# A graph network in one program: scatters in two halves and two lanes, and transposed count tiles kept in DRAM

## The chip, the cores and the metric

The kernel runs on one core of one Trainium2 chip. The time is device microseconds of one execution. Three runs of the kernel before took 4745.54 to 4747.76 us, with a median of 4747.6.

## The reference, cut to what matters

A graph has 6250 nodes with 128 features (float32) and 206,250 directed edges, sorted by `dst`. Four layers are applied, each as `x = x + f(relu(layernorm(x)))`:

```python
# layer 0: attention over the edges, softmax for each receiving node
e = sum(Q[dst] * K[src]) * scale
w = exp(e - segment_max(e, dst)[dst])
attn = segment_sum(w * V[src], dst) / segment_sum(w, dst);  out = h + attn @ Wo
# layer 1: sums of neighbours and of edge features
neigh = segment_sum(h[src] + edge_feat, dst);  out = leaky((2h + neigh) @ W1 + b1) @ W2 + b2
# layer 2: sums in the other direction, two batchnorms
agg = segment_sum(h[dst], src);  out = relu(bn(relu(bn(((1 + eps) h + agg) @ w1 + b1)) @ w2 + b2))
# layer 3: weighted sums
out = segment_sum(h[src] * edge_weight, dst)
```

## The kernel before, in words

The kernel works with dense matrices of edges. `HI` = 49 tiles of 128 nodes cover all nodes. For each of 49 tiles of receivers there is a count tile of 128 x 6272 numbers in float16 (1568 KB), which says how often each sender is joined to each receiver. A table of the same shape in float32 (`c.dense_weights`, 49 tiles of 3136 KB, rows 8192 numbers apart) holds the summed edge weights for the last layer. `gnn_program` is a list of stages. Each stage is a block: all engines run their own part, and a barrier ends it, so a stage lasts until its last engine is through.

- **setup_stage** loads the edges as 128 rows of `ROW` = 1612 (partition p holds the edges 1612 p and on), packs them and works out `c.place`, the address of each edge in the dense table.
- **count_stage** ("build") makes the count tiles: VectorE makes one-hot matrices, TensorE multiplies them (line 679), ScalarE evacuates (line 714) and SyncE stores the tiles (line 560). GpSimd meanwhile clears the dense table with 49 stores from a tile of zeros (line 94; three in flight, `c.zeroed`) and one pad, waits for all of them, and then starts on the scatters.
- **scatter_weights** is called by GpSimd in nearly every stage. One scatter (line 403) is an indirect DMA that adds one column of 128 edge weights to the dense table. Its 128 addresses must differ, and those of the scatters in flight too; since the edges are sorted by receiver, columns from far apart are taken. `PIECES` = 4 lanes have a semaphore each, and a scatter waits for the one before it on its lane, which is the fourth before it. `SHARES` says how many of the 1612 each stage issues: 180 in the build, 643 in attention, 390 in layer 1's dense block ("in"), 240 in layer 2's ("out"), the rest in 22 small stages, from 4 to 14 each.
- **attention_stage** goes through 49 tiles of receivers with 13 chunks of four sender tiles each. For each chunk TensorE makes scores (line 1100), turns the exponentials (line 1110) and sums (line 1121). VectorE adds the mask and takes maxima (line 1183), and multiplies the turned exponentials by the counts (line 1201). ScalarE takes exponentials (line 1165) and, after the last four chunks, makes the mask of the tile after the next in four parts (line 1153) out of a *transposed* count tile. SyncE, for tile t, waits until the masks of tile t - 2 are used, issues the transposed load into `c.mask_tiles` (line 1081), waits for the weighing of tile t - 2, issues the plain load into `c.count_tiles` (line 1085), waits for the division of tile t - 2 and stores its rows (line 1089). Each buffer is double.
- **dense_in_stage** (layer 1) multiplies count tiles, loaded plainly by SyncE (line 786), by the features in three bfloat16 parts (line 808), and adds the edge features, loaded by ScalarE's queue (line 796), with one-hot matrices (lines 815 and 841).
- **dense_out_stage** (layer 2) needs the counts the other way round. SyncE loads 343 pieces of 128 x 896 numbers with a transposing DMA (line 875) into a ring of 14; TensorE multiplies each by seven blocks (line 887); VectorE takes the sums out of PSUM (line 900).
- **dense_weighted_stage** (layer 3) waits until all scatters have landed (line 419), then loads the 49 tiles of the dense table on two queues and multiplies them (line 441).
- The stages named `general` handle graphs that the dense form can't hold. They run once through a loop here, since `c.good` is one.

## Time and profile before

| what | us |
|---|---|
| median of three runs | 4747.6 |
| the profiled execution's own time | 4743.46 |
| its span, first to last instruction | 4741.7 |
| TensorE busy with matmuls in the span | 3689.5 |
| GpSimd busy | 2620.0 |
| VectorE busy | 2265.8 |
| ScalarE busy | 1142.6 |

Busy time is the union of an engine's instructions; what an engine issues, waits or branches is not counted. The mean granted clock of TensorE was 0.905 of full speed. The kernel moved 881 MB by DMA, 186 GB/s in the mean. Times of a stage below run from the span's start, and stages are told apart by their barriers: build 44 to 993, attention 1062 to 2425, layer 1's dense block 2588 to 3383, layer 2's 3512 to 3999, the last one 4153 to 4711.

### The profile page before, as it was taken

How to read it: one execution, taken by the hardware profiler on the slowest of the kernel's cores; microseconds unless marked ns; L12 is line 12 of the kernel's file. 1: busy time of each engine (PE TensorE's matmuls, PEld its weight loads, DVE VectorE, ACT ScalarE, POOL GpSimd, SP SyncE). 2: the span in 40 equal slices, each digit the busy share in tenths (PEclk: the TensorE clock that was granted, in tenths of full speed). 3: DMA queues.
4: the chain of work that ended last, by engine and by line, in shares of the span. 5: the costliest groups of instructions: out<-in, count | busy, mean ns of one | idle time of the engine just before them, and what ended most of it. 6: DMA issues, size and time to landing. Idle time of an engine off the chain costs nothing. (4 is left out here: it accounts for less than half of the span.)

```text
span 4741.7 us, 65780 instructions
## 1 busy us (share of the span) xinstructions
PE 3689.5 (78%) x25023; PEld 2827.1 (60%) x25023; DVE 2265.8 (48%) x6910; ACT 1142.6 (24%) x1394; POOL 2620.0 (55%) x1712
## 2 busy tenths in 40 slices
PE   4777740027999999999953999999738897289997
PEld 3555530014777777777742878788524453189997
DVE  7999970034666666666635656555441102400000
ACT  2555530014545555455513000000120000200000
POOL 2000148867887878788316888788378884600000
PEclk8999975558999999999976999999879998689998
DMA  7999952239676776767633999999459996277774
GB/s 283 406 407 403 401 174 0 0 62 200 116 134 113 130 121 119 132 112 133 118 102 79 254 246 250 252 244 253 99 86 167 166 167 111 24 320 293 292 296 165
DMA packets 1212083, 881.10 MB, mean 186 GB/s; under 512 B 870135, under 2 KB 1156570, under 8 KB 1186427
## 3 DMA queue, kind: packets, MB, share of 16 engines
q1 hardware_dynamic: 696098, 507.18, 38.3%
q0 software_dynamic: 259984, 163.39, 19.8%
q10 hardware_dynamic: 255688, 206.33, 14.1%
q8 instruction: 201, 3.29, 0.3%
q14 instruction: 112, 0.91, 0.1%
HBM read 445.68 MB, written 273.68 MB: 152 GB/s over the span
## 5 line engine op out<-in xcount | busy, mean ns | idle before, releaser
L403 POOL DMA_INDIRECT dense_weights<-edge_w,place x1612 | 2527.7, 1568 | 716.6 <-issue 438.1
L1201 DVE TENSOR_TENSOR arena<-ps,arena 128x512 f32<-128x512 f32 (+1 forms) x637 | 420.5, 660 | 474.2 <-PE ps L1110 471.5
L1100 PE MATMUL ps<-arena 128*128 128x512 f32 (+1 forms) x1274 | 613.3, 571 | 38.0 <-DVE maxima L1183 36.8
L1121 PE MATMUL ps<-arena 128*128 128x129 f32 x4802 | 632.6, 275 | 0.3 <-DVE arena L1201 0.3
L441 PE MATMUL ps<-arena 128*128 128x128 f32 x4802 | 538.7, 276 | 58.9 <-DMA arena<-dense_weights 58.9
L1121 PEld LDWEIGHTS ps<-arena 128*128 128x128 f32 x4802 | 582.4, 191 | 1.6 <-issue 0.5
L441 PEld LDWEIGHTS ps<-arena 128*128 128x128 f32 x4802 | 538.5, 193 | 59.1 <-DMA arena<-dense_weights 59.1
L679 PE MATMUL ps<-arena 128*128 128x294 f16 (+5 forms) x2744 | 442.6, 299 | 152.9 <-DVE arena L613 151.6
L841 DVE TENSOR_SCALAR arena<-node_numbers,feature_keys 128x128 f32<-128x128 f32 x1764 | 395.2, 317 | 253.7 <-PE ps L815 247.4
L887 PE MATMUL ps<-arena 128*128 128x384 bf16 x2401 | 425.8, 333 | 115.7 <-DMA arena<-edge_counts 89.6
L679 PEld LDWEIGHTS ps<-arena 128*128 128x128 f16 x2744 | 316.9, 144 | 278.3 <-issue 131.1
L1110 PEld LDWEIGHTS ps<-ident,arena 128*128 128x128 f32 x2401 | 298.6, 141 | 279.8 <-issue 261.0
L613 DVE TENSOR_SCALAR arena<-arena 128x392 f16<-128x392 f16 (+3 forms) x1960 | 460.1, 311 | 0.0
L1165 ACT ACTIVATE arena<-arena,shift 128x512 f32<-128x512 f32 (+1 forms) x637 | 393.1, 683 | 254.3 <-DVE shift L1190 254.3
L808 PE MATMUL ps<-arena 128*128 128x384 bf16 x2401 | 400.3, 327 | 69.6 <-DMA arena<-edge_counts 69.6
L1183 DVE CUSTOM_DVE_ANT_0 arena<-ps,arena 128x512 f32<-128x512 f32 (+1 forms) x637 | 413.6, 650 | 58.0 <-ACT arena L1153 54.2
L887 PEld LDWEIGHTS ps<-arena 128*128 128x128 f16 x2401 | 227.1, 99 | 314.2 <-DMA arena<-edge_counts 140.2
L1153 ACT ACTIVATE arena<-arena,far_col 128x1536 bf16<-128x1536 f16 x196 | 311.2, 1590 | 416.4 <-DMA arena<-edge_counts 383.0
L815 PEld LDWEIGHTS ps<-arena 128*128 128x128 f32 x3528 | 400.3, 192 | 3.2
L815 PE MATMUL ps<-arena 128*128 128x128 f32 x3528 | 401.8, 275 | 0.0
L714 ACT ACTIVATE arena<-ps 128x784 f16<-128x784 f32 x392 | 322.9, 824 | 271.6 <-PE ps L679 268.8
L320 PE MATMUL ps<-ident,arena 128*128 128x128 f32 x350 | 61.3, 331 | 416.7 <-PEq L75 412.6
(245 smaller groups left out, 1982.7 us busy)
## 6 DMA issues: line engine op xcount, KB each, us to landing
dense_weights<-arena POOLq DMA_DIRECT2D x49, 3136.0 KB, 36.8
arena<-edge_counts SPq DMA_DIRECT2D x98, 1568.0 KB
arena<-in_edge_attr_dram ACTq DMA_DIRECT2D x196, 576.0 KB
arena<-dense_weights SPq DMA_DIRECT2D x25, 3136.0 KB
edge_counts<-arena SPq DMA_DIRECT2D x49, 1568.0 KB, 11.1
arena<-dense_weights ACTq DMA_DIRECT2D x24, 3136.0 KB
dense_weights<-edge_w,place POOLq DMA_INDIRECT x1612
h_table<-arena SPq DMA_DIRECT2D x16, 640.0 KB
```

Source lines behind the costliest of these rows:

```text
L403: nc.gpsimd.indirect_dma_start(c.dense_weights[:, :], bass.IndirectOffsetOnAxis(ap=c.place[:, j:j + 1], axis=0), c.weight[:, j:j + 1], Non ...
L441: last = nc.tensor.matmul(c.psum[t % 2][:, 0:D], ring[t % depth][:, h * P:(h + 1) * P], rows3[:, h, :], start=(h == 0), stop=(h == HI - 1))
L613: nc.vector.tensor_scalar(hot[n % HOT][:, 0:HI * WIDTH[k]], pattern[:, start_of[k]:start_of[k + 1]], hi_keys[:, q, k, b:b + 1], None, ALU. ...
L679: last = nc.tensor.matmul(banks[b % 3][:, d0:d1, 0:HI], low, spread[:, d0 - FIRST_D[k]:d1 - FIRST_D[k], :], start=(k == opens[e]), stop=(k ...
L808: last = nc.tensor.matmul(dense[:, 0:3 * D], count_tiles[t % 2][:, h, :], c.h_parts[:, h, :, :], start=(h == 0), stop=(h == HI - 1))
L815: last = nc.tensor.matmul(feats[:, 0:D], hots[m % HOT_F], loads[k // part][:, k % part, :], start=(k == 0), stop=(k == FEATURE_SLOTS - 1)) ...
L841: nc.vector.tensor_scalar(hots[m % HOT_F], c.node_f[:, :], c.feature_keys[:, col:col + 1], None, ALU.is_equal).then_inc(hot_ready, 1)
L887: last = nc.tensor.matmul(c.psum[k % 8][:, 0:3 * D], ring[n % depth][:, q, :], c.h_parts[:, t, :, :], start=(t == 0), stop=(t == HI - 1))
L1100: nc.tensor.matmul(ps_score[n % 3][:, 0:m * P], queries[:, t * P:(t + 1) * P], c.ht[:, a * P:(a + m) * P], start=True, stop=True).then_inc ...
L1121: last = nc.tensor.matmul(ps_sum[t % 2][:, 0:D + 1], turned[n % 4][:, q, :], h_rows[:, a + q, :], start=(a + q == 0), stop=(a + q == HI - 1))
L1183: nc.vector.tensor_tensor_reduce(out=score[:, a * P:(a + m) * P], in0=ps_score[n % 3][:, 0:m * P], in1=c.mask_tiles[t % 2][:, a:a + m, :]. ...
L1201: nc.vector.tensor_tensor(turned[n % 4][:, 0:m, :], ps_turn[n % 3][:, 0:m * P].rearrange("p (h d) -> p h d", d=P), c.count_tiles[t % 2][:, ...
```

## The change

1. **Edges in two halves.** A partition's row of 1612 is now two rows of 806: the first holds edges of the first half of the list, the second of the second half. Scatters 0 to 805 belong to the first half and touch only the dense rows of low receivers, up to a tile that `LOW_BLOCK` bounds; the others those of high ones. Two more flags check that the graph's blocks start where this assumes. The gathers of the general stages use the new order of edges too.
2. **Two lanes.** `PIECES` = 4 becomes `LANES` = 2, with 403 columns between the lanes as before; a scatter waits for the second before it.
3. **Scatters start earlier.** In the build, GpSimd clears the pad and 29 tiles, waits for these, and then issues 100 scatters, with one of the 20 clears that are left ahead of each fourth scatter. `SHARES` is new: 100 in the build, 690 in attention, 400 and 225 in the two dense blocks, 5 to 15 in the small stages.
4. **15 scatters in the last layer's block.** Its loads of tiles 0 to 19 wait for the scatters of the first half alone, those from tile 20 on for all.
5. **Transposed tiles kept.** Attention's SyncE now waits for the landing of each transposed tile, stores it to a new array `turned_counts` in DRAM, and ScalarE's mask (which overwrites the tile) waits for that store. Layer 2 loads its 343 pieces from that array with plain DMAs, 1792 bytes from each row.

```diff
 ROW = 1612
-PIECES = 4
-PER_PIECE = ROW // PIECES
+HALF_ROW = ROW // 2
+HALF_EDGES = P * HALF_ROW
+TAIL_COLS = EDGES - HALF_EDGES - (P - 1) * HALF_ROW
+LANES = 2
+PER_LANE = HALF_ROW // LANES
+FIRST_CLEARED = 29
+FIRST_DENSE = 20
+LOW_BLOCK = (1, 64)
+HIGH_BLOCK = (2, 32)
 SUBS = 52
...
 QUARTER = BLOCKS // 4
+assert FIRST_DENSE * PER_TILE <= LOW_BLOCK[0] * QUARTER + LOW_BLOCK[1]
+assert FIRST_CLEARED * PER_TILE >= HIGH_BLOCK[0] * QUARTER + HIGH_BLOCK[1]
 FAR_NODE = 8191
...
 PACK_PAD = PACK - P * ROW
-assert ROW == SUBS * SUB and P * ROW >= EDGES and PACK_PAD % SUB == 0 and PACK_PAD >= SLOTS_B * P
+assert HALF_ROW * 2 == SUBS * SUB and P * ROW >= EDGES and PACK_PAD % SUB == 0 and PACK_PAD >= SLOTS_B * P
 FAR = -1e30
...
 ZEROS_AT_ONCE = 3
-SHARES = {"build": 180, "n0": 14, "t0": 4, "q": 5, "attention": 643, "a0": 4, "v": 5, "o": 5, "b0": 4, "n1": 14, "h1": 8,
-          "in": 390, "a1": 4, "p1": 5, "p2": 5, "b1": 4, "n2": 14, "h2": 8, "out": 240, "a2": 4, "p3": 5, "bn1": 12, "p4": 5,
-          "bn2": 12, "b2": 4, "n3": 14}
+SHARES = {"build": 100, "n0": 15, "t0": 5, "q": 7, "attention": 690, "a0": 5, "v": 6, "o": 6, "b0": 5, "n1": 15, "h1": 10,
+          "in": 400, "a1": 5, "p1": 6, "p2": 6, "b1": 5, "n2": 15, "h2": 10, "out": 225, "a2": 5, "p3": 6, "bn1": 12, "p4": 6,
+          "bn2": 12, "b2": 5, "n3": 15, "last": 0}
+SHARES["last"] = ROW - sum(SHARES.values())
 assert sum(SHARES.values()) == ROW
...
 
-    if t == HI:
+    if t == 0:
         cleared = eng.dma_start(c.weight_pad, c.zero_source[0:1, :])
     else:
-        cleared = eng.dma_start(c.weight_tiles[t].rearrange("p (k f) -> p k f", f=ZERO_COLS),
+        cleared = eng.dma_start(c.weight_tiles[t - 1].rearrange("p (k f) -> p k f", f=ZERO_COLS),
                                 c.zero_source.unsqueeze(1).to_broadcast([P, 8, ZERO_COLS]))
...
                 def load_rows(rows, name, done):
-                    for a, b in ((0, 112), (112, P - 1)):
-                        sp.dma_start(rows[a:b, :], io[name][a * ROW:b * ROW].rearrange("(p c) -> p c", c=ROW)).then_inc(done, 16)
-                    sp.dma_start(rows[P - 1:P, 0:EDGES - whole],
+                    for a, b, at in ((0, P, 0), (0, 112, HALF_ROW), (112, P - 1, HALF_ROW)):
+                        first = (HALF_EDGES if at else 0) + a * HALF_ROW
+                        sp.dma_start(rows[a:b, at:at + HALF_ROW], io[name][first:first + (b - a) * HALF_ROW]
+                                     .rearrange("(p c) -> p c", c=HALF_ROW)).then_inc(done, 16)
+                    sp.dma_start(rows[P - 1:P, HALF_ROW:HALF_ROW + TAIL_COLS],
                                  io[name][whole:EDGES].rearrange("(p c) -> p c", p=1)).then_inc(done, 16)
...
 
-def scatter_weights(nc, c, pool, stage):
+def landed_after(n):
+
+    return [16 * len(range(k, n, LANES)) for k in range(LANES)]
+
+
+def scatter_weights(nc, c, pool, stage, clear=None):
 
...
     for n in range(first, first + SHARES[stage]):
-        j = n // PIECES + PER_PIECE * (n % PIECES)
-        if n >= PIECES:
-            pool.wait_ge(c.landed[n % PIECES], 16 * (n // PIECES))
+        half, i = divmod(n, HALF_ROW)
+        j = half * HALF_ROW + i // LANES + PER_LANE * (i % LANES)
+        if clear is not None:
+            clear(n - first)
+        if n >= LANES:
+            pool.wait_ge(c.landed[n % LANES], landed_after(n)[n % LANES])
+        if i == 0 and half == 1:
+            pool.wait_ge(c.landed[1], landed_after(n)[1])
         nc.gpsimd.indirect_dma_start(c.dense_weights[:, :], bass.IndirectOffsetOnAxis(ap=c.place[:, j:j + 1], axis=0),
-                                     c.weight[:, j:j + 1], None, compute_op=ALU.add).then_inc(c.landed[n % PIECES], 16)
+                                     c.weight[:, j:j + 1], None, compute_op=ALU.add).then_inc(c.landed[n % LANES], 16)
 
...
         def load(eng, first):
-            for k in range(PIECES):
-                eng.wait_ge(c.landed[k], 16 * PER_PIECE)
             for t in range(first, HI, 2):
+                if t - 2 < 0 or t - 2 < FIRST_DENSE <= t:
+                    for k, done in enumerate(landed_after(HALF_ROW if t < FIRST_DENSE else ROW)):
+                        eng.wait_ge(c.landed[k], done)
                 if t >= depth:
...
         with nc.Block() as block:
+            @block.gpsimd
+            def _(pool):
+                scatter_weights(nc, c, pool, "last")
+
             @block.sync
...
                 nc.gpsimd.memset(rows_f[:, (GROUPS_F - 1) * P:], FAR_NODE * 8192).then_inc(rows_cleared, 1)
-                for t in range(HI + 1):
+                def clear(t):
                     if t >= ZEROS_AT_ONCE:
...
                     zero_weights(pool, c, t)
+
+                def clear_later(n):
+                    t = FIRST_CLEARED + 1 + n // 4
+                    if n % 4 == 0 and t <= HI:
+                        clear(t)
+
+                for t in range(FIRST_CLEARED + 1):
+                    clear(t)
+                for k in range(ZEROS_AT_ONCE):
+                    pool.wait_ge(c.zeroed[k], 16 * len(range(k, FIRST_CLEARED + 1, ZEROS_AT_ONCE)))
+                scatter_weights(nc, c, pool, "build", clear_later)
                 for k in range(ZEROS_AT_ONCE):
                     pool.wait_ge(c.zeroed[k], 16 * len(range(k, HI + 1, ZEROS_AT_ONCE)))
-                scatter_weights(nc, c, pool, "build")
 
...
                 dve.wait_ge(summed, 1)
-                link(nc.vector.tensor_scalar(flags[:, 0:2], c.psum[0][:, 0:2], float(EDGES), None, ALU.is_equal))
-                link(nc.vector.tensor_tensor(c.good[:, :], flags[:, 0:1], flags[:, 1:2], ALU.mult))
+                nc.vector.tensor_scalar(flags[:, 0:2], c.psum[0][:, 0:2], float(EDGES), None, ALU.is_equal)
+                nc.vector.tensor_scalar(flags[:, 2:3], c.psum[0][:, 2:3], float(HALF_EDGES), None, ALU.is_le)
+                link(nc.vector.tensor_scalar(flags[:, 3:4], c.psum[0][:, 3:4], float(HALF_EDGES), None, ALU.is_ge))
+                link(nc.vector.tensor_tensor(flags[:, 4:6], flags[:, 0:2], flags[:, 2:4], ALU.mult))
+                link(nc.vector.tensor_tensor(c.good[:, :], flags[:, 4:5], flags[:, 5:6], ALU.mult))
                 link(nc.vector.tensor_scalar(c.bad[:, :], c.good[:, :], -1.0, 1.0, ALU.mult, ALU.add))
...
                             sp.wait_ge(tile_used, before + 1 - before // HI)
-                    sp.dma_start_transpose(ring[n % depth], c.counts[t][:, r * at_once * P:(r + 1) * at_once * P]
-                                           ).then_inc(loaded[n % depth], 16)
+                    sp.dma_start(ring[n % depth], c.turned_counts[t][:, r * at_once * P:(r + 1) * at_once * P]
+                                 .rearrange("p (h s) -> p h s", s=P)).then_inc(loaded[n % depth], 16)
 
...
         masks_loaded = [sem(f"masks_loaded{k}") for k in range(2)]
+        masks_kept = [sem(f"masks_kept{k}") for k in range(2)]
         counts_loaded = [sem(f"counts_loaded{k}") for k in range(2)]
...
                         sp.dma_start_transpose(c.mask_tiles[t % 2], c.counts[t]).then_inc(masks_loaded[t % 2], 16)
+                        sp.wait_ge(masks_loaded[t % 2], 16 * (t // 2 + 1))
+                        sp.dma_start(c.turned_counts[t].rearrange("p (h s) -> p h s", s=P), c.mask_tiles[t % 2]).then_inc(masks_kept[t % 2], 16)
                     if t >= 2:
...
                     if part == 0:
-                        act.wait_ge(masks_loaded[t % 2], 16 * (t // 2 + 1))
+                        act.wait_ge(masks_kept[t % 2], 16 * (t // 2 + 1))
                     nc.scalar.activation(tile.bitcast(BF16), tile, ACT.Relu, scale=FAR, bias=c.far_col[:, :]).then_inc(mask_made, 1)
...
         c.zeroed = [ctx.enter_context(nc.semaphore(f"weights_zeroed{k}")) for k in range(ZEROS_AT_ONCE)]
-        c.landed = [ctx.enter_context(nc.semaphore(f"weights_landed{k}")) for k in range(PIECES)]
+        c.landed = [ctx.enter_context(nc.semaphore(f"weights_landed{k}")) for k in range(LANES)]
         arena = sb("arena", [P, 41472])
...
         c.counts = [counts[t, :, :] for t in range(HI)]
+        turned_counts = nc.dram_tensor("turned_counts", (HI, P, HI * P), F16).ap()
+        c.turned_counts = [turned_counts[t, :, :] for t in range(HI)]
         c.dense_weights = nc.dram_tensor("dense_weights", (64 * P * ROW_W, 1), F32).ap()
```

## Rows read from the trace of the kernel before

**Rows 1.** The page: the span.
```profile
span 4741.7 us, 65780 instructions
```

**Rows 2.** Stages: start:end us, PE PEld DVE ACT POOL busy, clock, DMA share, GB/s.
```profile
44.00:993.00 949.00, 451.30 (x2805) 324.80 (x2805) 622.07 (x2245) 330.38 (x406) 347.19 (x244) 0.80 0.70 251
...
1062.00:2425.00 1363.00, 1321.74 (x8477) 1010.45 (x8477) 824.86 (x2107) 679.22 (x835) 995.06 (x643) 0.99 0.69 126
2588.00:3383.00 795.00, 786.24 (x5929) 632.10 (x5929) 464.44 (x1960) 0.00 (x0) 606.77 (x390) 0.99 0.95 246
3512.00:3999.00 487.00, 425.76 (x2401) 227.10 (x2401) 55.97 (x147) 0.00 (x0) 370.54 (x240) 0.96 0.99 163
4153.00:4711.00 558.00, 538.69 (x4802) 538.50 (x4802) 17.19 (x49) 0.00 (x0) 0.00 (x0) 0.98 0.71 283
```

**Rows 3.** Waits of two stretches, 1100:2400 and 2588:3383: us, times, longest.
```profile
ACT arena L1153 <- DMA arena<-edge_counts: 383.0, 48, 9.4
...
POOL dense_weights L403 <- DMA dense_weights<-edge_w,place: 82.5, 94, 3.8
...
POOL dense_weights L403 <- DMA dense_weights<-edge_w,place: 39.0, 51, 3.4
```

**Rows 4.** The page's costliest groups: the scatters.
```profile
L403 POOL DMA_INDIRECT dense_weights<-edge_w,place x1612 | 2527.7, 1568 | 716.6 <-issue 438.1
```

**Rows 5.** Timeline of GpSimd in attention: start, us, what, idle before.
```profile
1623.28 1.55 POOL L403 DMA_INDIRECT dense_weights<-edge_w,place  x1 [0.31 <-issue]
...
1626.98 1.55 POOL L403 DMA_INDIRECT dense_weights<-edge_w,place  x1 [0.30 <-issue]
...
1631.20 1.55 POOL L403 DMA_INDIRECT dense_weights<-edge_w,place  x1 [0.82 <-DMA dense_weights<-edge_w,place]
...
1636.12 1.55 POOL L403 DMA_INDIRECT dense_weights<-edge_w,place  x1 [1.51 <-DMA dense_weights<-edge_w,place]
```

**Rows 6.** Chain of waits: the last scatter's DMA; start, us.
```profile
4719.66 3.29 DMA general<-arena
```

**Rows 7.** A full and a quiet stretch of attention; columns as in rows 2.
```profile
1624.00:1640.00 16.00, 16.00 (x98) 11.66 (x97) 9.75 (x26) 6.32 (x11) 11.83 (x9) 1.00 1.07 207
1640.00:1650.00 10.00, 10.00 (x71) 8.04 (x69) 6.17 (x16) 7.52 (x7) 8.47 (x6) 1.00 0.24 2
```

**Rows 8.** DMA issues of 1140:2380: count, KB each, median us to landing.
```profile
attended<-arena SPq DMA_DIRECT2D x47, 64.0 KB, 5.9
```

**Rows 9.** DMA issues on the page; columns as in rows 8.
```profile
dense_weights<-arena POOLq DMA_DIRECT2D x49, 3136.0 KB, 36.8
...
edge_counts<-arena SPq DMA_DIRECT2D x49, 1568.0 KB, 11.1
...
arena<-states SPq DMA_DIRECT2D x1, 65.0 KB, 1.8
```

**Rows 10.** Timeline of GpSimd: the first clears.
```profile
53.88 3.04 POOL L94 DMA_DIRECT2D dense_weights<-arena  x3
64.82 0.98 POOL L94 DMA_DIRECT2D dense_weights<-arena  x1 [7.90 <-DMA dense_weights<-arena]
```

**Rows 11.** Timeline of one tile of attention: mask, exponential, turning.
```profile
1598.85 9.70 SPq L1081 DMA_TRANSPOSE arena<-edge_counts  x1
...
1612.31 1.58 ACT L1153 ACTIVATE arena<-arena,far_col 128x1536 bf16<-128x1536 f16 x1 [8.65 <-DMA arena<-edge_counts]
...
1617.94 0.39 ACT L1165 ACTIVATE arena<-arena,shift 128x128 f32<-128x128 f32 x1
...
1623.07 0.27 PE L1110 MATMUL ps<-ident,arena 128*128 128x128 f32 x1
...
1625.75 10.76 SPq L1081 DMA_TRANSPOSE arena<-edge_counts  x1
```

**Rows 12.** DMA issues of 656:664, the last count store, alone.
```profile
edge_counts<-arena SPq DMA_DIRECT2D x1, 1568.0 KB, 5.2
```

**Rows 13.** Groups of instructions of 3525:3990, layer 2.
```profile
L887 PE MATMUL ps<-arena 128*128 128x384 bf16 x2356 | 416.5, 332 | 48.9 <-DVE small L900 23.3 <-DMA arena<-edge_counts 22.9
```

More of the change, by code:

```diff
@@ L121, in setup_stage @@
     pad = c.scratch[0:PACK_PAD // SUB, 8600:8600 + SUB].bitcast(I32)
-    whole = (P - 1) * ROW
+    whole = EDGES - TAIL_COLS
+    halves = lambda x: x.rearrange("p (h c) -> p h c", h=2)
     with semaphores(nc, "s_") as sem:
@@ L133, in _ @@
             def _(pool):
-                nc.gpsimd.memset(src_rows[96:P, EDGES - whole:], 0).then_inc(pads_set, 1)
-                nc.gpsimd.memset(dst_rows[96:P, EDGES - whole:], FAR_NODE).then_inc(pads_set, 1)
-                nc.gpsimd.memset(c.weight[96:P, EDGES - whole:], 0.0).then_inc(pads_set, 1)
+                tail = HALF_ROW + TAIL_COLS
+                nc.gpsimd.memset(src_rows[96:P, tail:], 0).then_inc(pads_set, 1)
+                nc.gpsimd.memset(dst_rows[96:P, tail:], FAR_NODE).then_inc(pads_set, 1)
+                nc.gpsimd.memset(c.weight[96:P, tail:], 0.0).then_inc(pads_set, 1)
                 pool.wait_ge(pads_set, 3)
@@ L175, in _ @@
                 sp.wait_ge(packed_made, 1)
-                sp.dma_start(c.packed[0:P * ROW].rearrange("(p c) -> p c", c=ROW), packed).then_inc(packed_stored, 16)
+                sp.dma_start(c.packed[0:P * ROW].rearrange("(h p c) -> p h c", h=2, c=HALF_ROW), halves(packed)).then_inc(packed_stored, 16)
                 load_rows(c.weight, "edge_weight", weights_loaded)
                 sp.wait_ge(packed_stored, 32)
-                sp.wait_ge(weights_loaded, 48)
+                sp.wait_ge(weights_loaded, 64)
             @block.scalar
@@ L208, in _ @@
                 link(nc.vector.tensor_copy(edge_col, edge_col_i))
-                dve.wait_ge(rows_loaded, 96)
+                dve.wait_ge(rows_loaded, 128)
                 nc.vector.tensor_reduce(top, dst_rows.rearrange("p (s e) -> p s e", e=SUB), AX.X, ALU.max)
@@ L494, in count_stage @@
     first_i = first_i.bitcast(I32)
-    counts, flags = column[:, 12:14], column[:, 16:20]
+    counts, flags = column[:, 8:12], column[:, 12:20]
     base_i = column[0:QUARTER, 20:24].bitcast(I32)
@@ L629, in _ @@
                 link(nc.vector.memset(counts, 0.0))
+                for k, (q, b) in enumerate((LOW_BLOCK, HIGH_BLOCK)):
+                    nc.vector.tensor_copy(counts[b:b + 1, 2 + k:3 + k], c.block_starts[b:b + 1, q:q + 1])
                 dve.wait_ge(f_made, 1)
@@ L694, in _ @@
                 pe.wait_ge(evacuated, BLOCKS)
-                nc.tensor.matmul(c.psum[0][:, 0:2], c.ones[:, :], counts, start=True, stop=True).then_inc(summed, 1)
+                nc.tensor.matmul(c.psum[0][:, 0:4], c.ones[:, :], counts, start=True, stop=True).then_inc(summed, 1)
                 pe.wait_ge(c.inputs_loaded, 16 * c.setup_loads)
@@ L930, in _ @@
                 if edge_features is not None:
-                    nc.gpsimd.iota(ids, [[1, COLUMNS]], base=0, channel_multiplier=ROW).then_inc(ids_made, 1)
+                    for h in range(2):
+                        nc.gpsimd.iota(ids[:, h * HALF_ROW:(h + 1) * HALF_ROW], [[1, HALF_ROW]], base=h * HALF_EDGES,
+                                       channel_multiplier=HALF_ROW).then_inc(ids_made, 1)
                 trips = pool.value_load(c.columns_i[0:1, 0:1], min_val=1, max_val=COLUMNS)
```

6 lines of the change are left out of this document (3 added, 3 removed).

## Prediction

> **What bounds the kernel now.** I read the page first (the span [rows 1]), then busy times of the engines stage by stage [rows 2], then who waits for whom in the long stages [rows 3], and last how long DMAs take to land. The program is a row of blocks with a barrier after each, and every block holds a share of the 1612 scatters that GpSimd issues [rows 4]. So a block lasts as long as the longer of two things: its own work, and its scatters. The stages differ in which one it is. In the first long one (44 to 993 us) TensorE is busy 451 us of 949 and GpSimd is the last: it clears the dense table and then issues 180 scatters, at 1.85 us each. Attention (1363 us, TensorE busy 1322) and layer 1's dense block (795 us, 786) are bound by TensorE, and GpSimd is done in 995 and 607 us of instructions. Layer 2's block (487 us) is nearly even: TensorE 426, GpSimd 371 of instructions, DMA engines 0.99 busy. The last block (558 us, TensorE 539) holds no scatter.
>
> **What decides: two lanes instead of four.** A scatter waits until the scatter four before it has landed; with the change, the one two before it. Two scatters follow each other at 1.85 us (1.55 of work and 0.30 to issue, [rows 4, 5]), so nothing is lost while a scatter lands within 3.4 us of its start (two steps of 1.85 less the 0.3). Alone on the chip it does: the nearest operation, an accumulating scatter of 128 rows of 512 B, landed 3.29 us after its start [rows 6]. Beside other traffic it does not. In attention, while the DMA engines are full (share 1.07, [rows 7]), GpSimd waited: the scatter at 1631.20 for that of 1623.28, 7.92 us, the one at 1636.12 for that of 1626.98, 9.14 us [rows 5]. And a small store of 64 KB in the same stretches takes 5.9 us to land [rows 8], against 1.8 for a 65 KB load on a quiet chip [rows 9]. The scatter of 1623.28 was issued at the end of a quiet stretch and still took 7.9, so I take it that the latency comes from the traffic beside it and not from its own forerunners. With two in flight the spacing is then half the latency: 4.0 us at 7.9, 3.1 us at 5.9.
>
> A sentence of the Trainium skill speaks against this (DMA: Bandwidth & Descriptors, "Anatomy of one DMA"): a DMA from GpSimd costs some 2.0 us fixed and then its bytes over 436 GB/s. By it a scatter of 512 bytes would take 2 us whatever runs beside it, two lanes would never bind, and the time would be that of the first rival below; the measured 7.92 and 9.14 us [rows 5] differ from it, and the 3.29 on a quiet chip [rows 6] is nearer.
>
> **Part by part.**
>
> *Build (before: 949 us).* The clears go out three in flight, 36.8 us to landing each [rows 9], 12.3 us apiece, so the thirty that must be done before the first scatter are in at 54 + 29 x 12.3 = 410 us. Then come 20 rounds of one clear and four scatters. Both go through GpSimd's queue. No row shows a scatter behind a clear. If it lands after the clear: a clear without companions takes 10.9 us (the fourth, at 64.82, waits for the first, of 53.88, [rows 10]), some 12 beside the count stores, the pair behind it lands at 14, the next pair starts at 14.3 and 16.1, the next clear at 18. If it passes the clear, a round lasts as long as a clear, 12.3 us. If the second pair too suffers 5.9 us of latency beside stores, 24 us. I take 18 (16.6 once the count stores are over at 665 us): 14 rounds to 662, six more to 762, the last 20 scatters 37 us, 4 to land: end at 803 us against 993, **-190** (-290 to -60). The count work itself is over earlier (the last count store was issued about 660 us, [rows 12]), so it does not bind.
>
> *Attention, its own path.* SyncE now waits for each transposed tile, stores it, and ScalarE's mask waits for that store. Before, the load was issued at 1598.85, the mask began 13.5 us later, the last exponential ended at 1618.33 and TensorE turned it at 1623.07: 4.7 us of slack [rows 11]; ScalarE waited for the tile 8.0 us each time (383.0 in 48, [rows 3]) and could afford it. A 1568 KB store alone took 5.2 us [rows 12], the median beside the clears 11.1 [rows 9]. It will be nearly alone, since loads and transposes are over by then: 5.2 + 0.4 to wake SyncE and issue. That is 0.9 us beyond the slack, 49 x 0.9 = 44 us, and some 14 us at the start, where the second load now waits for the first and both stores go beside the zeroing of three tables: **+58** (+38 at 5.2 and no more to wake SyncE, +347 with the 11.1). Behind SyncE's wait stand the plain count load and the row store; both wait for the end of the tile anyway, 13 us later. The count tiles in layer 2 are bought with 49 stores more, which nobody else waits for.
>
> *Attention, scatters.* Before, some 14 fit in a period of 26.9 us (1598.85 to 1625.75, [rows 11]). Now, in 27.8 us: 8 us at 4.0, 5 us at 3.1, the 5.5 us of the store at 3.1, and 9.3 quiet ones at 1.85: 2.0 + 1.6 + 1.8 + 5.0 = 10.4. 49 periods hold 510 and the start some 17. Of 690 scatters 163 are left when TensorE is through, and follow on a quiet chip: 163 x 1.85 = **+302**. (Contention at 5.9 all through: 11.8 in a period, tail 175; at 9.14: 9.4, tail 390.)
>
> *Layer 1 dense block.* The DMA engines are 0.95 busy [rows 2], but only 51 of 390 scatters waited [rows 3], so most landed in under 7.4 us. I take 5.9 for 13.2 of the 16.2 us of a tile and quiet for 3: 4.3 + 1.6 = 5.9 scatters a tile, 289 in 795 us; 111 of 400 are left, **+205** (0 at a latency under 3.4; at 7.1, 250 done, +278).
>
> *Layer 2 dense block.* TensorE waited 22.9 us for transposed tiles after the start [rows 13]; plain loads of 1792-byte rows move the same 77 MB without the transposes, so this goes: 465 us. The 225 scatters beside a half-busy DMA (77 MB in 465 us) land in perhaps 3.8 us, 2.05 apart: 461 us. **-25** (-36 if the clock too is granted as in layer 1, 0.99 for 0.96 [rows 2], and the scatters keep up; +116 at 3.1 apart).
>
> *The rest.* Twenty-two small blocks get one or two scatters more and mostly have room; the first normalisation stores 3.2 MB beside its 15: **+10** with one more load per table in the setup. The last block issues its 15 scatters in some 30 us while TensorE works on tiles that wait for the first half alone: 0. The flags and counts are a few operations of 0.16 us: 0.
>
> Summed: -190 + 58 + 302 + 205 - 25 + 10 = **+360**. The profiled execution took 4743.5 us (span 4741.7 and 1.8 around it), so 5103.5; the median of the runs before lies 4.1 above it: **5108 us**.
>
> **Rivals.**
>
> *Two lanes don't bind (faster).* The long latencies are scatters queueing behind each other, and with two in flight each lands in under 3.4 us. For it: in layer 1, with DMA full, six of seven scatters landed in time for the fourth behind them [rows 3]. Against it: the 7.92 us of 1623.28 [rows 5], and the 5.9 us of a store on another queue [rows 8]. Then both tails vanish: 4743.5 - 190 + 58 - 25 + 10 = 4597, 4601 as a median. It decides at a latency of 3.4 us. 5%.
>
> *Half of it.* Fewer in flight shorten the latency to 5.9 in attention's full stretches and 4.5 in layer 1's: tails 175 and 795 us at 2.4 = 331, so 69 x 1.85 = 128. Sum +156, 4903 as a median. 20%.
>
> *The mask's store binds.* At 11.1 us to land, a period becomes 26.9 + 6.8 = 33.7 us and holds 12.4 scatters: path +347, and 66 scatters left, +122, for 58 + 302: 5217. Against it: the clears, which made the 11.1, are over by then. 10%.
>
> *Heavier.* Latency 9.1 in attention, 7.1 in layer 1, spacing 3.1 in layer 2: +390 + 278 + 116 for 302 + 205 - 25: 5410. 5%.
>
> *The forecast:* 60%, own range 4990 to 5260.
>
> The halves, as an idea, do what they say: the build ends earlier in every case. What changes the sign is the number of lanes.
>
> **How the numbers follow.** Three runs lie within 2.2 us, so 0.2% (9.5 us) is about what can be told from no change. Range 4900 to 5290: it takes in the half case and cuts the ends. Faster: the first rival, and a little of the half case with a quick build, 0.06; within 0.2%: 0.02; slower 0.92.
>
> **What would show it.** Right: in the table by stage, attention has a stretch of 250 to 400 us at its end with TensorE idle, the DMA share near the 0.24 of a quiet stretch [rows 7] and GpSimd still scattering; layer 1's block too, 100 to 280 us. GpSimd's waits for its own DMAs, 82.5 + 39.0 us before, become many hundreds, and the tile period of attention grows by less than 2 us. Build ends near 800. Wrong: TensorE busy to the end of both blocks (two lanes enough), a period of over 30 us (the store), a tail in layer 2, or a build that ends past 930.

## The result, and the profile after

The changed kernel took 5288.6 us (median of four runs, 5279.4 to 5301.1) against 4746.6 for the kernel before: a ratio of 1.1145, 95% interval 1.1121 to 1.1169. The forecast was 5108, with a range from 4900 to 5290. The result stands at the very end of that range: 5288.6 as measured, and 5291 if the ratio is put on the 4747.6 us from which the forecast was worked out. The sign and the place of the loss were as forecast; its size was not: the profiled execution grew by 543 us where the sum said 360.

First the page of the changed kernel: the span, which answers to [rows 1], the scatters, to [rows 4], and a row of the DMA issues (KB each, median us to landing), to [rows 9].

```profile
span 5284.9 us, 65841 instructions
...
L427 POOL DMA_INDIRECT dense_weights<-edge_w,place x1612 | 2556.9, 1586 | 1717.4 <-DMA dense_weights<-edge_w,place 1278.1
...
turned_counts<-arena SPq DMA_DIRECT2D x49, 1568.0 KB, 5.2
```

The 1612 scatters are busy for nearly as long as before (2556.9 us for 2527.7), so the instruction itself costs the same. Before them GpSimd now stands idle for 1717.4 us instead of 716.6, and 1278.1 of these end with the landing of a scatter of its own. Where that idle time lies, the busy times by stage show. Below are the five long stages, as in [rows 2], and then two stretches inside attention and layer 1 (start:end us, us, busy PE PEld DVE ACT POOL, clock, DMA share, GB/s).

```profile
42.90:803.90 761.00, 452.98 (x2805) 324.98 (x2805) 621.12 (x2250) 330.56 (x406) 254.79 (x164) 0.88 0.83 314
879.70:2657.40 1777.70, 1327.69 (x8477) 1012.30 (x8477) 825.78 (x2107) 676.00 (x834) 1066.24 (x690) 0.88 0.64 141
2827.20:3908.60 1081.40, 786.16 (x5929) 631.94 (x5929) 462.89 (x1960) 0.00 (x0) 621.50 (x400) 0.86 0.73 181
4046.00:4538.50 492.50, 409.41 (x2401) 238.92 (x2401) 55.91 (x147) 0.00 (x0) 346.78 (x225) 0.91 0.70 161
4696.50:5254.50 558.00, 538.33 (x4802) 538.14 (x4802) 17.16 (x49) 0.00 (x0) 23.09 (x15) 0.98 0.72 283
2265.00:2655.00 390.00, 0.00 (x0) 0.00 (x0) 0.00 (x0) 0.00 (x0) 323.69 (x210) 0.50 0.22 0
3625.00:3905.00 280.00, 0.00 (x0) 0.00 (x0) 0.00 (x0) 0.00 (x0) 232.75 (x150) 0.50 0.22 0
```

The last two rows are nearly all of the loss. For 390 us at the end of attention and 280 us at the end of layer 1's block no engine but GpSimd does anything: 210 and 150 scatters follow each other at 1.86 us, the DMA engines are 0.22 busy, the granted clock is the lower of its two levels. TensorE's work in both stages has the same length as before (1327.7 and 786.2 us busy for 1321.7 and 786.2).

The waits of the changed kernel, in attention, layer 1's block and layer 2's (us, times, longest), answer to [rows 3]:

```profile
ACT arena L1202 <- DMA turned_counts<-arena: 621.3, 48, 17.4
POOL dense_weights L427 <- DMA dense_weights<-edge_w,place: 555.8, 191, 7.0
...
PE ps L1159 <- ACT arena L1214: 16.1, 12, 13.3
...
POOL dense_weights L427 <- DMA dense_weights<-edge_w,place: 370.8, 126, 6.9
...
POOL dense_weights L427 <- DMA dense_weights<-edge_w,place: 109.5, 132, 3.6
```

GpSimd waited 82.5 and 39.0 us in attention and layer 1 before, and 555.8 and 370.8 now. The largest row, ScalarE's 621.3 us for the kept tiles, is no loss: TensorE waited for ScalarE's exponentials (line 1214) 16.1 us in all. A large wait is to be followed to whoever waits behind it.

One tile of attention in the timeline of GpSimd (start, us, what, idle before), which answers to [rows 5]:

```profile
1619.18 1.54 POOL L427 DMA_INDIRECT dense_weights<-edge_w,place  x1 [0.30 <-DMA dense_weights<-edge_w,place]
1621.03 1.55 POOL L427 DMA_INDIRECT dense_weights<-edge_w,place  x1 [0.30 <-issue]
1626.89 1.54 POOL L427 DMA_INDIRECT dense_weights<-edge_w,place  x1 [4.31 <-DMA dense_weights<-edge_w,place]
1628.74 1.54 POOL L427 DMA_INDIRECT dense_weights<-edge_w,place  x1 [0.30 <-issue]
1633.58 1.54 POOL L427 DMA_INDIRECT dense_weights<-edge_w,place  x1 [3.30 <-DMA dense_weights<-edge_w,place]
1635.43 1.55 POOL L427 DMA_INDIRECT dense_weights<-edge_w,place  x1 [0.30 <-issue]
1641.40 1.54 POOL L427 DMA_INDIRECT dense_weights<-edge_w,place  x1 [4.43 <-DMA dense_weights<-edge_w,place]
```

Each scatter waits for the second before it: the one at 1626.89 for that of 1619.18 (7.71 us), 1633.58 for 1626.89 (6.69), 1641.40 for 1633.58 (7.82). They go out in pairs, because the second of a pair has landed too by the time the first has. SyncE's queue in the same 22 us shows what they run beside: the transposed load, and the store that keeps it.

```profile
1622.24 8.95 SPq L1128 DMA_TRANSPOSE arena<-edge_counts  x1
1633.72 0.32 SPq L1130 DMA_DIRECT2D turned_counts<-arena  x1
```

### The profile page after: what moved, and what is told of

Same layout as the page of the kernel before. It is cut to its first block and busy times, and to the rows that moved or that the text cites. A ratio compares the mean times of both kernels' runs of the same rounds, so it can differ in the third digit from the quotient of the medians.

```text
span 5284.9 us, 65841 instructions
## 1 busy us (share of the span) xinstructions
PE 3684.2 (70%) x25023; PEld 2843.1 (54%) x25023; DVE 2263.8 (43%) x6915; ACT 1139.7 (22%) x1394; POOL 2647.7 (50%) x1713
## 5 line engine op out<-in xcount | busy, mean ns | idle before, releaser
L427 POOL DMA_INDIRECT dense_weights<-edge_w,place x1612 | 2556.9, 1586 | 1717.4 <-DMA dense_weights<-edge_w,place 1278.1
L931 PE MATMUL ps<-arena 128*128 128x384 bf16 x2401 | 409.4, 333 | 95.8 <-DMA arena<-turned_counts 71.8
L723 PEld LDWEIGHTS ps<-arena 128*128 128x128 f16 x2744 | 317.0, 144 | 276.9 <-issue 130.0
L1202 ACT ACTIVATE arena<-arena,far_col 128x1536 bf16<-128x1536 f16 x196 | 311.2, 1591 | 656.7 <-DMA turned_counts<-arena 621.3
L852 PE MATMUL ps<-arena 128*128 128x384 bf16 x2401 | 400.2, 327 | 75.1 <-DMA arena<-edge_counts 75.1
L931 PEld LDWEIGHTS ps<-arena 128*128 128x128 f16 x2401 | 238.9, 100 | 266.1 <-DMA arena<-turned_counts 72.0
L1159 PE MATMUL ps<-ident,arena 128*128 128x128 f32 x2401 | 368.8, 274 | 16.6 <-ACT arena L1214 16.1
```

Source lines behind the costliest of these rows:

```text
L427: nc.gpsimd.indirect_dma_start(c.dense_weights[:, :], bass.IndirectOffsetOnAxis(ap=c.place[:, j:j + 1], axis=0), c.weight[:, j:j + 1], Non ...
L723: last = nc.tensor.matmul(banks[b % 3][:, d0:d1, 0:HI], low, spread[:, d0 - FIRST_D[k]:d1 - FIRST_D[k], :], start=(k == opens[e]), stop=(k ...
L852: last = nc.tensor.matmul(dense[:, 0:3 * D], count_tiles[t % 2][:, h, :], c.h_parts[:, h, :, :], start=(h == 0), stop=(h == HI - 1))
L931: last = nc.tensor.matmul(c.psum[k % 8][:, 0:3 * D], ring[n % depth][:, q, :], c.h_parts[:, t, :, :], start=(t == 0), stop=(t == HI - 1))
L1159: last = nc.tensor.transpose(ps_turn[n % 3][:, q * P:(q + 1) * P], score[:, (a + q) * P:(a + q + 1) * P], c.ident[:, :])
```

## The experiments

My theory: the loss is the two lanes alone, and a scatter's time to land is set by the traffic of the other queues. The rivals: scatters queue behind each other; the kept tiles cause it; the halves, or the larger shares of attention and layer 1, cause it. The stage times of all kernels, from barrier to barrier in the profiled executions (us; "small" are the 22 small stages, setup and store together):

| kernel | build | attention | layer 1 | layer 2 | last | small | sum |
|---|---|---|---|---|---|---|---|
| before, 4 lanes | 949 | 1363 | 796 | 488 | 558 | 588 | 4742 |
| changed, 2 lanes | 761 | 1778 | 1081 | 492 | 558 | 614 | 5285 |
| before, 2 lanes | 950 | 1585 | 1061 | 532 | 559 | 593 | 5280 |
| before, 1 lane | 1206 | 2493 | 1633 | 895 | 558 | 758 | 7543 |
| changed, 4 lanes | 691 | 1400 | 796 | 446 | 558 | 613 | 4503 |
| the same without kept tiles | 688 | 1363 | 796 | 488 | 558 | 613 | 4506 |
| changed, 3 lanes | 715 | 1513 | 901 | 447 | 559 | 617 | 4751 |
| changed, 4 lanes, new shares | 645 | 1405 | 802 | 445 | 559 | 592 | 4448 |
| the same, 6 lanes | 648 | 1405 | 796 | 445 | 558 | 592 | 4445 |
| changed, 2 lanes, less traffic | 750 | 1626 | 939 | 501 | 558 | 618 | 4992 |
| changed, 2 lanes, no kept tiles | 776 | 1657 | 1080 | 506 | 558 | 620 | 5197 |

Each row is one execution. The build of "changed, 2 lanes" and of the last two rows is the same code and took 761, 750 and 776 us, so differences of that size in a stage say little. The kernels with one and three lanes, with two in the kernel before, and with less traffic were executed once each.

**The lanes alone, in the kernel before.** One edit, nothing of the halves:

```diff
-PIECES = 4
+PIECES = 2
```

> The kernel before with two lanes in place of four, nothing else. Theory A (a scatter's latency beside other traffic comes from that traffic, so two lanes space the scatters at half the latency): in attention some 10.6 scatters a tile of 26.9 us instead of 14, about 100 of 643 left when TensorE is through, 190 us more; layer 1's block leaves about 138 of 390, 258 us more; layer 2's block is paced by 240 scatters at 2.15 us, 33 us more; in all about 5235 us. Theory B (the latency was scatters queueing behind each other, and the slowdown comes from another part of the change): under 4780 us, no tails.

Measured: 5281.3 us, beside 4748.8 for the kernel before: +532.6. Two lanes alone cost about what the whole change costs. That the sums are so close is a coincidence, as the kernel with four lanes below shows: in the changed kernel two lanes cost more, and the rest of the change gives some of it back. The same edit with `PIECES = 1`:

> The kernel before with one lane: a scatter starts when the last has landed, so each is alone in flight and the spacing shows its own latency. Theory A: in the full stretches of attention and of layer 1 a lone scatter still takes 6 to 7.5 us, in layer 2 about 4, on a quiet chip 2.95: about 7500 us. Theory B (own forerunners): a lone scatter takes about 3 us everywhere, spacing 3.2 us: about 6600 us.

Measured: 7544.8 us. With one lane each scatter starts when the one before it has landed, so the distance between two is the time to land plus the waking. The groups of its scatters, in the first 1360 us of attention, in 800 us of its tail, and in the first 790 us of layer 1's block (count, and idle time before them):

```profile
L403 POOL DMA_INDIRECT dense_weights<-edge_w,place x299: 1546/1546/1565, 1347.4 to 2706.3; - x150
  DMA dense_weights<-edge_w,place: 898.0, 298
...
DMA to landing us min/median/max: 2.9/3.1/9.5
...
L403 POOL DMA_INDIRECT dense_weights<-edge_w,place x244: 1546/1546/1565, 3000.6 to 3796.8; - x122
  DMA dense_weights<-edge_w,place: 422.1, 244
...
DMA to landing us min/median/max: 2.9/3.0/3.2
...
L403 POOL DMA_INDIRECT dense_weights<-edge_w,place x134: 1545/1549/1672, 4043.0 to 4832.0; - x134
  DMA dense_weights<-edge_w,place: 582.2, 133
...
DMA to landing us min/median/max: 2.9/6.2/10.0
```

In the quiet tail a step is 1.55 + 422.1/244 = 3.28 us. In attention it is 1.55 + 898.0/298 = 4.56 in the mean over quiet and full stretches, in layer 1's block 1.55 + 582.2/133 = 5.93. One scatter in flight has no forerunner to queue behind. Alone on a quiet chip it lands in 3.0 us; beside the loads of layer 1 the median is 6.2 and the longest 10.0. In attention the median is only 3.1, with single ones up to 9.5: there the full and the quiet stretches take turns.

**The change with four lanes.** The lanes of a half lie 201 or 202 columns apart:

```diff
-LANES = 2
-PER_LANE = HALF_ROW // LANES
+LANES = 4
+LANE_AT = [sum(len(range(k, HALF_ROW, LANES)) for k in range(m)) for m in range(LANES)]
...
-        j = half * HALF_ROW + i // LANES + PER_LANE * (i % LANES)
+        j = half * HALF_ROW + i // LANES + LANE_AT[i % LANES]
...
-            pool.wait_ge(c.landed[1], landed_after(n)[1])
+            for k, done in enumerate(landed_after(n)):
+                pool.wait_ge(c.landed[k], done)
```

> The changed kernel with four lanes (columns 202, 202, 201 and 201 to a lane) instead of two, all else kept. Theory A: layer 1's tail goes altogether (400 scatters in 760 us), attention's shrinks to 0 to 60 us, layer 2's block becomes TensorE's at 440 us, the build ends at 760 to 804: 4500 to 4600 us, faster than the kernel before by 150 to 240 us. A rival (the loss lies in the shares of 690 and 400 scatters, and in the stores beside them): above 4900 us.

Measured: 4487.5 us (median of four, 4484.5 to 4505.2; the row of the table is of the longest), a ratio of 0.9448 (0.9432 to 0.9464). Its 690 scatters of attention, with their idle time:

```profile
L428 POOL DMA_INDIRECT dense_weights<-edge_w,place x690: 1543/1545/1564, 806.2 to 2141.5; - x173
...
  DMA dense_weights<-edge_w,place: 94.4, 111
```

All are out 1336 us after the stage began, before TensorE is through; both tails are gone. Everything in the change but the lanes makes the kernel 5.5% faster, so the halves are not what costs, and the lanes more than undo it. The build is even 70 us shorter than with two, and attention 378. In the kernel before, going to two lanes cost attention 222 us and the build nothing: there no clear stands between the scatters, attention has 47 fewer of them, and no kept tile is stored beside them. So the same step costs 533 us in one kernel and 801 in the other.

**Kept tiles, with four lanes and with two.** The first is the kernel just shown without step 5 of the change, the second the changed kernel without it:

```diff
-                        sp.wait_ge(masks_loaded[t % 2], 16 * (t // 2 + 1))
-                        sp.dma_start(c.turned_counts[t].rearrange("p (h s) -> p h s", s=P), c.mask_tiles[t % 2]).then_inc(masks_kept[t % 2], 16)
...
-                            act.wait_ge(masks_kept[t % 2], 16 * (t // 2 + 1))
+                            act.wait_ge(masks_loaded[t % 2], 16 * (t // 2 + 1))
...
-                    sp.dma_start(ring[n % depth], c.turned_counts[t][:, r * at_once * P:(r + 1) * at_once * P]
-                                 .rearrange("p (h s) -> p h s", s=P)).then_inc(loaded[n % depth], 16)
+                    sp.dma_start_transpose(ring[n % depth], c.counts[t][:, r * at_once * P:(r + 1) * at_once * P]
+                                           ).then_inc(loaded[n % depth], 16)
```

> As the run with four lanes, and without the kept tiles: attention stores no transposed tile and layer 2 transposes as before. If keeping the tiles pays once the lanes don't bind, this is some 0 to 50 us slower than that run: layer 2's block 487 us for 440, against 23 us in attention and what the stores cost the scatters. If the stores cost more than they save, it is faster, about 4540 us.

> The changed kernel (two lanes) without its step 5: no transposed tile is stored, the mask waits for the load, and layer 2 transposes its 343 pieces itself. With four lanes this step cost 37 us in attention and gave 43 back in layer 2. Theory A: with two lanes the store also costs scatters, 478 in attention's first 1380 us against 526 in 1360 us of the kernel before with two lanes. Then without it attention starts its tail with some 165 left instead of 211: 1360 + 165 x 1.87 = about 1665 us for 1778, and layer 2 takes about 515 for 492: sum 5190 to 5215 us. Theory B: the store costs its path alone here too: attention 1740, layer 2 530, sum 5280 to 5295.

Measured: 4499.6 us with four lanes (0.9472, 0.9444 to 0.9499) and 5200.5 with two (1.0964, 1.0946 to 1.0982). With four lanes the kept tiles cost attention 37 us and give layer 2 back 43; the intervals of the two kernels overlap, so keeping the tiles can't be told from not keeping them. With two lanes they cost 88 us: 121 are lost in attention and 14 come back in layer 2 (the build's 15 are no effect of theirs, as said below the table). Without the stores 543 scatters fit into attention's first 1380 us, with them 478. The first row is of the kernel without them, the second of the changed kernel.

```profile
L427 POOL DMA_INDIRECT dense_weights<-edge_w,place x543: 1543/1545/1564, 895.8 to 2273.5; - x181
```

```profile
L427 POOL DMA_INDIRECT dense_weights<-edge_w,place x478: 1543/1545/1566, 880.4 to 2258.6; - x160
```

65 scatters at 1.86 us are 121 us, the whole difference of the stage. Two costs are in it: without the stores TensorE is through some 20 us earlier, and 10 of the 543 stand in the quiet time after that; the other 55 are what the stores take from the scatters beside TensorE, about 1.2 a tile. The rival that the store costs only its path (5280 to 5295) falls.

**Two lanes with less traffic.** The plain count loads of attention stop after two tiles and the edge-feature loads of layer 1 after one:

```diff
-                    if t < HI:
+                    if t < 2:
                         sp.dma_start(c.count_tiles[t % 2], c.counts[t].rearrange("p (h d) -> p h d", d=P)
...
-                    for h in range(4):
+                    for h in range(4 if t == 0 else 0):
...
```

The waits for these loads go with them, so VectorE and TensorE do the same work on stale numbers, and the result is not that of the reference.

> The changed kernel, two lanes, with traffic left out: attention loads its plain count tiles for the first two tiles alone, and layer 1's block its edge features for the first tile alone (the sums use stale ones). Theory A (the latency is that of the traffic beside the scatter): attention's tail shrinks from 395 us to about 280, layer 1's from 286 to about 100, in all about 4980 us. A rival (the latency under load belongs to the scatter with two in flight, whatever runs beside it): both tails as in the changed kernel, about 5285 us.

Measured: 4993.3 us, 295 less than the changed kernel, with the lanes untouched. Scatters in the first 790 us of layer 1's block, and its row by stage, here and then in the changed kernel:

```profile
L427 POOL DMA_INDIRECT dense_weights<-edge_w,place x323: 1547/1552/1674, 2668.5 to 3456.8; - x162
...
2668.00:3458.00 790.00, 783.50 (x5899) 628.95 (x5900) 460.00 (x1955) 0.00 (x0) 502.35 (x323) 0.99 0.45 104
```

```profile
2827.00:3617.00 790.00, 783.03 (x5903) 629.00 (x5904) 461.37 (x1956) 0.00 (x0) 382.10 (x246) 0.99 0.92 247
```

With the DMA share down from 0.92 to 0.45, 323 scatters land where 246 did, beside the same work on TensorE and VectorE. So it is the other queues' traffic that lengthens the latency; whether by its bytes or by its number of packets, this run does not tell apart. At that share they still stand 2.45 us apart, for 1.86 in the quiet tail; how much of the rest belongs to the traffic left, and how much to the other engines' work, no run shows. The Trainium skill (DMA: Bandwidth & Descriptors, "Queues, rings and completion order") says that a DMA engine takes turns between the queues, a packet at a time; by that rule a small transfer waits at each engine for the others' packets, and the direction of this run agrees. No run here shows the single turns.

**Three lanes**, by the edit of the four:

> The changed kernel with three lanes (269, 269 and 268 columns). Theory A, spacing = (latency + 0.3) / lanes, not under 1.85: 2.3 us beside traffic, so attention is left with about 45 scatters (80 us of tail), layer 1's block with about 40 (75 us), layer 2's is TensorE's: about 4650 us. If four lanes gained by something else than this, it would lie near the 5289 us of two lanes or the 4487 us of four.

Measured: 4752.4 us, the time of the kernel before, and 100 above what I expected.

```profile
L428 POOL DMA_INDIRECT dense_weights<-edge_w,place x622: 1543/1545/1564, 831.6 to 2210.1; - x156
  DMA dense_weights<-edge_w,place: 285.3, 182
...
L428 POOL DMA_INDIRECT dense_weights<-edge_w,place x344: 1547/1552/1671, 2518.0 to 3306.9; - x172
  DMA dense_weights<-edge_w,place: 193.6, 142
```

68 scatters of attention and 56 of layer 1's block are left when TensorE is nearly through, 230 us of tail; I had expected 45 and 40, and the build is 24 us longer than with four lanes, which I had not counted. Three steps of 1.85 less the 0.3 allow a latency of 5.3 us, and the scatters beside a full DMA take 6 to 8.

**Four lanes and new shares, then six lanes.** Eighty scatters in the build, 700 and 410 in the two dense blocks of attention and layer 1, the small stages at their shares of before, 38 in the last block:

```diff
-SHARES = {"build": 100, "n0": 15, "t0": 5, "q": 7, "attention": 690, "a0": 5, "v": 6, "o": 6, "b0": 5, "n1": 15, "h1": 10,
...
+SHARES = {"build": 80, "n0": 14, "t0": 4, "q": 5, "attention": 700, "a0": 4, "v": 5, "o": 5, "b0": 4, "n1": 14, "h1": 8,
...
```

> The changed kernel with four lanes and other shares: 80 scatters in the build, 700 in attention, 410 in layer 1's block, the old shares in the small stages, 42 left to the last block. If scatters hide wherever GpSimd is not the last engine, this gains over the run with four lanes some 37 us in the build and 25 us in the small stages and loses nothing elsewhere: about 4430 us. If the build is bound by the count work by now, or 42 scatters delay the last block's loads, 4450 to 4500 us.

Measured: 4446.1 us, a ratio of 0.9361 (0.9345 to 0.9377), better than both kernels. Against four lanes with the shares of the change the build gives 46 us and the small stages 21; attention and layer 1 pay 11. By the medians the gain is 41 us.

> The kernel with four lanes and the new shares (4446 us), with six lanes. Theory A: a scatter's latency is set by the traffic of the other queues and not by how many scatters are in flight. Then GpSimd's waits for landings in attention (102.8 us in 109 with four lanes) and in layer 1 (40 us in 45) go nearly to zero, since no latency beyond a clear's reaches 10.8 us; but TensorE already ends attention and the build ends with its count work, so only layer 1's block comes back, from 801.7 to 796 us: 4438 to 4447 us. Theory B: scatters queue behind each other, so six in flight land later in proportion: the waits stay near 100 and 40 us and the time is 4446 us or above it.

Measured: 4443.6 us (0.9358, 0.9340 to 0.9376), which can't be told from four lanes. The waits can. With six lanes, attention and layer 1's block:

```profile
L428 POOL DMA_INDIRECT dense_weights<-edge_w,place x700: 1543/1545/1564, 759.4 to 2054.4; - x175
...
  DMA dense_weights<-edge_w,place: 2.2, 2
...
L428 POOL DMA_INDIRECT dense_weights<-edge_w,place x410: 1549/1553/1625, 2329.1 to 3090.1; - x137
  issue: 124.7, 409
```

102.8 us of waits in attention with four lanes became 2.2, and layer 1's 48.3 nothing. With four lanes a scatter is waited for when it takes over 7.1 us to land (four steps of 1.85 less the 0.3), with six when it takes over 10.8. 109 did the first in attention. Had each landed later in proportion to the number in flight, half as late again, it would have taken over 10.7 us, and nearly all of these waits would be there still. So these scatters don't queue behind each other one by one; a small growth this run would not show.

Two scatters in attention stand 4.55, 2.89, 2.22, 1.94 and 1.85 us apart with 1, 2, 3, 4 and 6 lanes, in layer 1's block 5.90, 3.21, 2.30, 1.94 and 1.86. In attention the first figure is of the kernel before, where no kept tile is stored; that kernel has 2.59 with two lanes. A finer test is an estimate from the 133 one-lane steps of layer 1's block: let each last as long as it did, or two (three) steps of 1.85 if that is longer, and share it among two (three) scatters. That gives 3.03 us with two lanes and 2.20 with three, where 3.21 and 2.30 were measured. So with company scatters stand some 5% further apart than the lone one's latency makes them; whether they land that much later, or wait for one another's unequal landings, no run tells.

## Why the prediction was right in its sign and wrong in its size

*Build, -190: it was -188*, by the mechanism given, and so close by luck. The timeline of GpSimd in the build of the changed kernel:

```profile
465.29 1.35 POOL L104 DMA_DIRECT2D dense_weights<-arena  x1
466.94 1.59 POOL L427 DMA_INDIRECT dense_weights<-edge_w,place  x1 [0.30 <-issue]
...
480.44 1.54 POOL L427 DMA_INDIRECT dense_weights<-edge_w,place  x1 [9.53 <-DMA dense_weights<-edge_w,place]
...
483.64 1.18 POOL L104 DMA_DIRECT2D dense_weights<-arena  x1
```

The scatter of 466.94, issued behind a clear, lands only 13.5 us later (14 was taken, from the clear's start), and this round from clear to clear is 18.4 us for my 18. But the thirteen rounds beside the count stores took 19.9 us each in the mean (404.35 to 663.21), and the last six 14.1 to 14.3, where I had 18 and 16.6: two errors that cancel. The build ended at 803.9, where 803 was forecast; the same code took 776 us in another execution, for 761 here.

*Attention's own path, +58: +23.* TensorE's last sums began 1382 us after the stage's start instead of 1360. The group of the transposed loads (durations, first and last start):

```profile
L1128 SPq DMA_TRANSPOSE arena<-edge_counts x49: 8664/9722/21660, 879.8 to 2191.2; - x49
```

The last is issued 1311 us after the first, where it was 1289 (1062.8 to 2351.8). The store does land in 5.2 us, but the 0.9 us a tile that I put beyond the slack is not there: the whole growth is 22 us for my 58, and 15.6 of it lie before the fourth transposed load (afterwards the period is 27.05 us for 26.90). The tile loaded at 1622.24 shows where the wait went; the rows are its first mask part, its last exponential and the turning of that:

```profile
1639.68 1.58 ACT L1202 ACTIVATE arena<-arena,far_col 128x1536 bf16<-128x1536 f16 x1 [12.62 <-DMA turned_counts<-arena]
...
1645.32 0.39 ACT L1214 ACTIVATE arena<-arena,shift 128x128 f32<-128x128 f32 x1
...
1646.47 0.27 PE L1159 MATMUL ps<-ident,arena 128*128 128x128 f32 x1
```

The mask began 17.4 us after the load's issue, where it was 13.5 [rows 11]: 4.0 later, not 5.6. The last exponential ended 0.8 us before TensorE turned it, where it was 4.7. So the wait used up the slack almost exactly; over 47 tiles the mask began 17.7 us after the load in the mean, for 12.9 before. With four lanes it was 18.1, and the path grew by 37. Why the tile was ready sooner than the sum of its parts is open. "The mask's store binds" is out.

*Attention's scatters, +302: +392.* This is the first step that failed. I gave a period 10.4 scatters and it held 9.3 (478 in 1380 us). I had taken 7.9 us of latency for 8 us of the tile and, for the rest of its full stretches, the 5.9 of a 64 KB store [rows 8]. The chain of pairs above shows 7.7, 6.7 and 7.8 one after the other, over 22 us, where my full stretches and the store made 18.5. A store that another queue issues is no measure of a scatter's latency. 211 scatters were left for 163. What the kept tile's store takes away I had priced right (1.2 scatters of a tile, 59 in all; the run without it showed 55).

*Layer 1, +205: +286*, by the same mis-sized term. The waits in the timeline of its block:

```profile
3099.33 1.55 POOL L427 DMA_INDIRECT dense_weights<-edge_w,place  x1 [0.30 <-issue]
...
3107.46 1.55 POOL L427 DMA_INDIRECT dense_weights<-edge_w,place  x1 [4.71 <-DMA dense_weights<-edge_w,place]
...
3113.69 1.55 POOL L427 DMA_INDIRECT dense_weights<-edge_w,place  x1 [2.77 <-DMA dense_weights<-edge_w,place]
```

3107.46 waited for 3099.33, 8.13 us, and 3113.69 for 3107.46, 6.23. With one lane the median scatter of this block took 6.2 us to land, and 790 us held 134 scatters, 2.75 in a tile of 16.2 us. An estimate from that: if 3 us of the tile are quiet (0.9 scatters at 3.28), the other 13.2 hold 1.85, one each 7.1 us. That is a latency of 6.8 us, where I took 5.9 and got 5.9 scatters a tile for the 5.0 there were. The rival "heavier", with 9.1 us in attention and 7.1 in layer 1, gave 390 and 278, and these two came to 392 and 286. For attention that is luck: the pairs above show 7 to 8 us and not 9.1, and the 9.4 scatters of a period don't follow from it (18.5 us at 4.7 and 9.3 at 1.85 make 9.0, a tail of 433). The 11.8 scatters at 5.9 us don't add up either: 18.5 us at 3.1 and 9.3 at 1.85 make 11.0, a tail of 248 us for 175, so the rival "half of it" should have stood at 4977, not 4903. The third term of "heavier", scatters 3.1 us apart in layer 2, was wrong (2.19). I gave it 5%, although [rows 5] showed 7.9 and 9.1 and only the store spoke for less.

*Layer 2, -25: +5.* Two errors of opposite sign. The floor was put too high: TensorE's work ended 436 us after the start, not 465, since the stalls on transposes went (22.9 us) and TensorE was also busy for less, 409.4 us for 425.8 with the same 2401 matmuls; with four lanes the block takes 446. And 225 scatters stood 2.19 us apart (109.5 us of waits above), not 2.05, which put a tail of some 50 us behind TensorE that I had not forecast.

*Small stages, +10: +26.* "Mostly have room" was wrong, and lanes have next to no part in it: four lanes with the shares of the change show 613 for 588, four lanes with the old shares there 592. Those 21 us for 23 extra scatters are 0.9 us each, half a step of 1.85, as if half of the extra ones found no room.

*Last block, 0: 0*, with 15 scatters and with 38.

Together 2 + 55 + 81 + 30 + 16 = 184 us missed. The scatters' terms in attention and layer 1 alone were 90 and 81 too small; the path's, 35 too large, hid some of that. The cause itself, lanes, is shown from both sides: taking two away from the kernel before costs 533 us, giving two back to the changed one gains 801. The first rival, lanes that don't bind, would have needed a latency under 3.4 us; even alone in flight a scatter's mean step in attention was 4.56, a latency of 4.3.

The sentence of the Trainium skill that I weighed (2 us fixed and then bytes over the rate; DMA: Bandwidth & Descriptors, "Anatomy of one DMA") is not far off on the quiet chip, where a scatter lands 3.0 us after its start, 1.55 of them GpSimd's own work, and doesn't hold beside full queues, where the traces show 6 to 8.

## What to carry to other kernels

With small DMAs that wait for their forerunner, count how many must be in flight from the latency they have beside the heaviest traffic: here 7 to 8 us over a step of 1.85 makes four to five, and in the changed kernel three or two cost 265 and 801 us against four. Take that latency from the same kind of transfer in the same stretch, not from another queue's; where the trace has one row that shows it, weigh it above ten rows of something else. And move work that is hidden behind an engine only so far as its rate, which the change may itself lower, still fits.

## What the runs showed that I had not expected

- A scatter's latency hardly depends on how many are in flight, but on what else moves: with one in flight a step is 3.28 us on a quiet chip and 5.93 beside layer 1's loads.
- A store of 1568 KB on another queue, 5.2 us long, costs a GpSimd with two lanes 1.2 scatters, though it waits for nothing of the store: 55 for the 49 of them, or some 100 us. With four, GpSimd's waits in attention are 94.4 us with the stores and 87.6 without.
- With six lanes the first scatter of the build held GpSimd for 30.4 us, right behind a clear; with four the longest took 3.1. I did not look for the cause, and the build was 3 us longer.

```profile
405.94 30.36 POOL L428 DMA_INDIRECT dense_weights<-edge_w,place  x1 [0.30 <-issue]
```
